# A gated cross-attention block: the small attention's probabilities turned by DMA as fp16 halves, and a new plan of a batch

**Profiler page.** The page is one execution under the profiler, slowest core; times in us unless marked ns, Lnnn a source line. Parts: engine busy times, 40 slices in busy tenths (PEclk is TensorE's granted clock), DMA queues, the critical chain, the costliest instruction groups (busy, mean ns, idle before and its releaser), DMA issues.

```text
span 1398.8 us, 34572 instructions
## 1 busy us (share of the span) xinstructions
PE 1265.0 (90%) x14472; PEld 912.5 (65%) x14472; DVE 1034.4 (74%) x1762; ACT 818.2 (58%) x1476; POOL 661.4 (47%) x555
## 2 busy tenths in 40 slices
PE   6789798989999999999998989899999999889998
PEld 4366576766666666667675767676666666557776
DVE  5797777768686868596868687786868685866776
ACT  1346466665666565666565656656665666555664
POOL 3135355454544554444444545445354454544654
PEclk9799999999999999999999999999999999999999
DMA  6204303030313030302112030303031200010000
GB/s 162 62 2 111 78 13 76 13 75 13 76 12 76 12 76 12 71 11 50 35 32 56 13 76 13 76 13 76 13 76 13 60 13 15 1 26 2 8 8 13
DMA packets 122277, 57.27 MB, mean 41 GB/s; under 512 B 108262, under 2 KB 117706, under 8 KB 122122
## 3 DMA queue, kind: packets, MB, share of 16 engines
q1 hardware_dynamic: 122122, 55.07, 17.5%
HBM read 15.38 MB, written 0.82 MB: 12 GB/s over the span
## 4 chain that ended last, share of the span: by engine, by line
PE 59%; DVE 20%; ACT 11%; DMA 5%; issue 4%; POOL 0%; SPq 0%; ACTq 0%; DVEq 0%; POOLq 0%
PE psum L755 13%; DVE p_lo L430 9%; PE psum L736 7%; PE psum L835 7%; PE psum L737 6%; PE psum L738 6%; DMA cT_both<-c_new 5%; PE psum L771 4%; DVE mx L1281 3%; PE psum L867 3%; ACT p_hi L964 3%; PE psum L783 3%; ACT p_hi L959 2%; ACT p L963 2%; PE psum L889 2%
## 5 line engine op out<-in xcount | busy, mean ns | idle before, releaser
L430 POOL TENSOR_TENSOR p_lo<-p,p_hi 128x768 f16<-128x768 f32 (+1 forms) x144 | 273.7, 1905 | 412.8 <-ACT p_hi L959 261.5
L1281 DVE TENSOR_REDUCE mx<-psum 128x1 f32<-128x512 f32 (+1 forms) x585 | 355.0, 651 | 70.6 <-PE psum L835 66.6
L958 ACT ACTIVATE p<-psum 128x768 f32<-128x768 f32 (+1 forms) x256 | 214.0, 836 | 276.7 <-PE psum L738 276.7
L430 DVE TENSOR_TENSOR p_lo<-p,p_hi 128x768 f16<-128x768 f32 (+1 forms) x240 | 326.3, 1359 | 28.6 <-ACT p_hi L959 25.5
L755 PEld LDWEIGHTS psum<-c_both,p_hi 128*128 128x128 f16 x4992 | 283.1, 99 | 88.9 <-issue 31.6
L755 PE MATMUL psum<-c_both,p_hi 128*128 128x97 f16 (+1 forms) x4992 | 326.1, 207 | 5.5 <-ACT acc_sb L974 5.4
L736 PE MATMUL psum<-qk_hi,cT_both 97*128 97x384 f16 (+1 forms) x768 | 259.7, 338 | 30.1 <-ACT p_hi L959 19.4
L737 PE MATMUL psum<-qk_lo,cT_both 96*128 96x384 f16 (+1 forms) x768 | 258.5, 337 | 0.0
L738 PE MATMUL psum<-qk_hi,cT_both 96*128 96x384 f16 (+1 forms) x768 | 256.3, 334 | 0.0
L835 PE MATMUL psum<-cT_both,qk_hi 96*128 96x512 f16 (+1 forms) x585 | 201.9, 371 | 30.7 <-DVE mx L1281 14.3
L963 ACT ACTIVATE p<-psum 128x384 f32<-128x384 f32 (+1 forms) x256 | 130.0, 508 | 151.0 <-PE psum L738 151.0
(11 more groups left out here) (201 smaller groups left out, 2082.2 us busy)
## 6 DMA issues: line engine op xcount, KB each, us to landing
c_both<-c_new SPq DMA_DIRECT2D x16, 768.0 KB, 4.0
ctx_nat<-in_ctx_dram SPq DMA_DIRECT2D x16, 528.0 KB
aT<-a_new SPq DMA_TRANSPOSE x64, 2.9
wg<-in_L_ffn_e_gate_dram SPq DMA_DIRECT2D x1, 1024.0 KB, 5.5
wu<-in_L_ffn_e_up_dram SPq DMA_DIRECT2D x1, 1024.0 KB, 7.9
wd<-in_L_ffn_e_down_dram SPq DMA_DIRECT2D x8, 128.0 KB, 5.1
out_dram<-x SPq DMA_DIRECT2D x4, 200.0 KB
x<-in_x_dram SPq DMA_DIRECT2D x1, 600.0 KB
```

The source lines that it names most:

```text
L430: engine.tensor_tensor(p_lo[0:m, i % 3, 0:w], p32[0:m, i % 3, 0:w], p_hi[0:m, i % 3, 0:w], ALU.subtract).then_inc(lo_made(b, i)[0], 1)
L958: a(to32, src, ACT.Exp, scale=DH ** -0.5)
L1281: v.tensor_reduce(mx[:, rt, part:part + 1], bank[:, 0:w], AX.X, ALU.max)\
```

**Starting point.**

| | before |
|---|---|
| median of 3 runs | 1397.75 us (1396.24 to 1400.17) |
| profiled execution | 1400.51 us, span 1398.8 us |
| PE (matmul) busy | 1265.0 us, 90% |
| DVE (VectorE) busy | 1034.4 us, 74% |
| ACT (ScalarE) busy | 818.2 us, 58% |
| POOL (GpSimd) busy | 661.4 us, 47% |
| DMA, mean | 41 GB/s |
| granted TensorE clock | 0.98 of full speed |

**Reference program.**

```python
def _L0_ffn_ref(X, norm1_w, ...):
    ...
    h = rmsnorm(X, norm1_w)
    q = (h @ wq).reshape(B, S, N_HEADS, D_HEAD)
    k = (h @ wk).reshape(B, S, N_HEADS, D_HEAD)
    v = (h @ wv).reshape(B, S, N_HEADS, D_HEAD)
    scores = jnp.einsum('bshd,bthd->bhst', q, k) * scale
    attn = jax.nn.softmax(scores, axis=-1)
    ctx = jnp.einsum('bhst,bthd->bshd', attn, v).reshape(B, S, d)
    X = X + ctx @ wo
    ...
x = x + jnp.tanh(g_xattn[0]) * _L0_xattn_ref(_layernorm(x, axis=-1), ctx_768, ...)
x = x + jnp.tanh(g_ffn[0]) * _L0_ffn_ref(_layernorm(x, axis=-1), ...)
```

**Patch.** The exponentials of the small attention are written as an fp16 high half (ScalarE, straight from the scores) and an fp32 copy; GpSimd subtracts for the low half. Both exponents are shifted by the logarithm of 1024. Four DMA transposes per batch (two halves of the heads, high and low) turn tiles of 128x128, so the buffers are padded to 128. The values are split in fp16 halves as well, and the product takes three fp16 passes per head. The `f` units of a batch go from 17 to 11, `pT_both` shares its bytes with `kbd`, and the places of the units, of `LO_POOL`, of the `p` units (now 3 to 21) and of the split of the context (now places 18 and 19 of the batch before) change.

```diff
-    for n, i in enumerate((0, 0, 1, 1)):
+    for n, i in enumerate((0, 1, 2, 3)):
         plan[i].append(("q", n))
-    plan[7].append(("y1", 0))
+    plan[6].append(("y1", 0))
...
-    for n, i in enumerate((9, 10, 11, 12, 13, 14, 13, 14, 15, 16, 15, 16, 17, 18, 19, 20, 23)):
+    for n, i in enumerate((8, 9, 11, 11, 12, 12, 17, 18, 19, 20, 23)):
         plan[i].append(("f", n))
...
-    CTX_AT, NORM1_AT, ACC0_AT, NORM2_AT = 0, 7, 14, 22
-    LO_POOL = (5, 7, 9, 11, 13, 16, 18, 20, 22)
+    CTX_HI_AT, CTX_LO_AT, NORM1_AT, ACC0_AT, NORM2_AT = 18, 19, 6, 14, 22
+    LO_POOL = (4, 5, 8, 9, 10, 16, 18, 20, 22)
...
-    F_LOAD = {0: .3, 1: 2.1, 6: 0, 7: 0, 8: 0, 9: 0, 10: .4, 11: .4, 12: .4, 13: .4, 14: .3, 15: .3, 16: .3}
+    F_LOAD = {0: .3, 1: 2.4, 6: .4, 7: .4, 8: .3, 9: .3, 10: .3}
+    SELF_AT = {12: (0, 1), 13: (2, 3)}
...
-    share = {i: 0 for i in range(4, 21)}
+    share = {i: 0 for i in range(3, 22)}
...
-    plan[21].append(("m", 0))
+    plan[22].append(("m", 0))
...
+            def turn_probs(c):
+
+                for n, signal in enumerate((pt_in0, pt_in1)):
+                    sp.wait_ge(self_lo, c * 4 + 4)
+                    heads = slice(n * HALF, (n + 1) * HALF)
+                    for k in range(2):
+                        sp.dma_start_transpose(pT[k][:, heads, :], ex_16[k][:, heads, :].rearrange("p h t -> p (h t)")).then_inc(signal, 16)
...
                     ctx_made(b + 1, 1 - parity)
                     turn(b - 1, 1)
+                    turn_probs(b - 1)
                     turn(b, 0)
...
+            def self_rest(c, g4):
+
+                pool.wait_ge(exp_out, c * 4 + (g4 + 1))
+                heads = slice(4 * g4, 4 * g4 + 4)
+                g.tensor_tensor(ex_16[1][0:S, heads, 0:S], ex[:, g4, :, :], ex_16[0][0:S, heads, 0:S],
+                                ALU.subtract).then_inc(self_lo, 1)
...
                     if n == 0:
-                        pe.wait_ge(aux_free, free)
                         pe.wait_ge(ct_in, (b + 1) * 16)
+                    if part == 0 and rt % 3 == 0 and rt // 3 < 4:
+                        pe.wait_ge(aux_free, out_of(("q", rt // 3)))
...
-                elif n < 10:
-                    pe.wait_ge(exp_out, b * 4 + (n - 5))
-                    for k in range(4):
-                        t = tr(bank[0:S, k * S:(k + 1) * S], ex[:, n - 6, k, :], ident[0:S, 0:S])
-                elif n < 14:
-                    pe.wait_ge(pt_out, b * 4 + (n - 9))
-                    for k in range(4):
-                        t = mm(bank[0:S, k * (DS + 1):(k + 1) * (DS + 1)], pT[:, n - 10, k * S:(k + 1) * S],
-                               v9[:, 4 * (n - 10) + k, :], start=True, stop=True)
...
+                elif n < 8:
+                    pe.wait_ge((pt_in0, pt_in1)[n - 6], (b + 1) * 32)
+                    for h in range((n - 6) * HALF, (n - 5) * HALF):
+                        k = h % HALF
+                        for p, w in ((pT[0], v9[0]), (pT[0], v9[1]), (pT[1], v9[0])):
+                            t = mm(bank[0:S, k * (DS + 1):(k + 1) * (DS + 1)], p[0:S, h, 0:S], w[:, h, :],
+                                   start=(k == 0 and p is pT[0] and w is v9[0]), stop=(k == HALF - 1 and p is pT[1]),
+                                   skip_group_check=True)
...
             def self_exp(free, c, g):
                 act.wait_ge(aux_free, free + 1)
-                a(ex[:, g, :, :], ex[:, g, :, :], ACT.Exp, scale=DS ** -0.5).then_inc(exp_out, 1)
+                if c:
+                    act.wait_ge(pt_in1 if g > 1 else pt_in0, c * 32)
+                a(ex_16[0][0:S, 4 * g:4 * g + 4, 0:S], ex[:, g, :, :], ACT.Exp, bias=shift[:, 0:1], scale=DS ** -0.5)
+                a(ex[:, g, :, :], ex[:, g, :, :], ACT.Exp, bias=shift[:, 0:1], scale=DS ** -0.5).then_inc(exp_out, 1)
...
+                    if i == CTX_HI_AT and b + 2 < B:
+                        ctx_hi_parts(b + 2, kind, parity)
...
-                    f_inc(cp(v9[:, :, 0:DS], bank[0:S, 2 * P:3 * P].rearrange("p (h d) -> p h d", d=DS)), b, "v")
+                    vh = bank[0:S, 2 * P:3 * P].rearrange("p (h d) -> p h d", d=DS)
+                    f_inc(cp(v9[0][:, :, 0:DS], vh), b, "v", True)
+                    f_inc(tt(v9[1][:, :, 0:DS], vh, v9[0][:, :, 0:DS], ALU.subtract), b, "v_lo")
```

More of the change, by code:

```diff
@@ L65, in flamingo_kernel @@
     plan = {i: [] for i in range(UNITS)}
-    for n, i in enumerate((0, 0, 1, 1)):
+    for n, i in enumerate((0, 1, 2, 3)):
         plan[i].append(("q", n))
-    plan[7].append(("y1", 0))
+    plan[6].append(("y1", 0))
     plan[20].append(("y0", 0))
-    plan[7].append(("ln", 0))
-    plan[7].append(("xf", 0))
-    for n, i in enumerate((9, 10, 11, 12, 13, 14, 13, 14, 15, 16, 15, 16, 17, 18, 19, 20, 23)):
+    plan[6].append(("ln", 0))
+    plan[6].append(("xf", 0))
+    for n, i in enumerate((8, 9, 11, 11, 12, 12, 17, 18, 19, 20, 23)):
         plan[i].append(("f", n))
@@ L122, in flamingo_kernel @@
     NE = 4 * EU
-    CHAIN = {3: ["y1"], 4: ["ln"], 6: ["xf", 0], 7: [1], 8: [2, 3, 4, 5], 10: [6, 7], 11: [8, 9], 12: [10, 11], 13: [12, 13],
-             14: [14], 15: [15], 16: ["rs"], 18: ["h2", 16], 19: ["r"]}
+    CHAIN = {3: ["y1"], 4: ["ln"], 6: ["xf", 0], 7: [1], 8: [2, 3, 4, 5], 12: [6], 13: [7], 14: [8], 15: [9],
+             16: ["rs"], 18: ["h2", 10], 19: ["r"]}
     CHAIN.update({22 + 2 * n: [("ru", n)] for n in range(RT_UNITS)})
@@ L144, in flamingo_kernel @@
     TOTAL = END + sum(u[0] not in NO_BANK for u in LAST)
-    def by_act(u):
-        return u[0] == "f" and 6 <= u[1] < 10
     def numbered(units):
@@ L156, in numbered @@
             k += u[0] not in NO_BANK
-            free += u[0] not in NO_BANK and not by_act(u)
+            free += u[0] not in NO_BANK
         return at
@@ L169, in aux_base @@
     def aux_base(b, kind):
-        fixed = {"prep": (0, 0), "first": (AT_FIRST, AT_FIRST), "end": (END, END - 4 * (B - 2) - 4)}
-        return fixed.get(kind) or ((b - 1) * A + AT_LOOP, (b - 1) * (A - 4) + AT_LOOP)
+        fixed = {"prep": (0, 0), "first": (AT_FIRST, AT_FIRST), "end": (END, END)}
+        return fixed.get(kind) or ((b - 1) * A + AT_LOOP, (b - 1) * A + AT_LOOP)
     def batch_of(unit, b):
         return b + {"q": 1, "p": 1, "m": 1, "y0": 0}.get(unit[0], -1)
-    F_STEPS = ["stats", "aggr", "qT", "v", "mx0", "mx1", "mx2", "mx3", "rc0", "rc1", "rc2", "rc3",
+    F_STEPS = ["stats", "aggr", "qT", "v", "v_lo", "mx0", "mx1", "mx2", "mx3", "rc0", "rc1",
                "stats2", "aggr2"]
@@ L187, in flamingo_kernel @@
     SET_POOL = ["-1/2", "zero ident", "ident", "zero ident16", "ident16", "zero c_new", "ones c_new", "ones end",
-                "pad qk_hi0", "pad qk_hi1", "lnr0", "minus one", "pad p_hi", "pad p_lo", "mx", "ones v9", "ones mask",
+                "pad qk_hi0", "pad qk_hi1", "lnr0", "minus one", "pad p_hi", "pad p_lo", "mx", "ones v9", "zero v_lo", "zero ex_hi", "zero ex_lo", "shift", "ones mask",
                 "mask above", "head_mask", "zero a_new", "n1"] + [f"rank of {e}" for e in range(E)] + \
@@ L255, in flamingo_kernel @@
         qT = sb("qT", [D, S])
-        kbd = sb("kbd", [D, H, S])
-        v9 = sb("v9", [S, H, DS + 1])
+        v9 = [sb(f"v9{k}", [S, H, DS + 1], F16) for k in range(2)]
+        ex_16 = [sb(f"ex{k}", [P, H, P], F16) for k in range(2)]
+        shift = sb("shift", [S, 1])
         mx4 = sb("mx4", [S, 4, 4])
         ex = sb("ex", [S, 4, 4, S])
-        pT = sb("pT", [S, 4, GW])
+        pT_both = sb("pT_both", [P, 2, H, P], F16)
+        pT = [pT_both[:, k, :, :] for k in range(2)]
+        kbd = pT_both[:, :, :, :].rearrange("p k h t -> p (k h t)").bitcast(F32)[:, 0:H * S].rearrange("p (h s) -> p h s", s=S)
         s_rc = sb("s_rc", [S, H])
@@ L289, in flamingo_kernel @@
                  "aux_full", "aux_free", "hi_out", "max_step", "acc_rcp", "f_step", "pool_step",
-                 "exp_out", "pt_out", "lo_pool", "ctx_hi", "acc_norm", "w_split", "h_hi_out", "router_exp", "h_lo_out", "hid_hi_out", "hid_lo_out", "top", "gu_full", "silu_out", "hid", "down_full", "sum2",
+                 "exp_out", "pt_in0", "pt_in1", "self_lo", "lo_pool", "ctx_hi", "acc_norm", "w_split", "h_hi_out", "router_exp", "h_lo_out", "hid_hi_out", "hid_lo_out", "top", "gu_full", "silu_out", "hid", "down_full", "sum2",
                  "fin", "out_done", "ct_in", "c_in", "at_in", "x0_in", "wide_full", "wide_free"]
@@ L295, in flamingo_kernel @@
         aux_full, aux_free, hi_out, max_step, acc_rcp, f_step, pool_step = (sm[n] for n in names[16:23])
-        exp_out, pt_out, lo_pool, ctx_hi, acc_norm, w_split, h_hi_out, router_exp, h_lo_out, hid_hi_out, hid_lo_out, top, gu_full, silu_out, hid, down_full, sum2, fin, out_done, ct_in, c_in, at_in, x0_in, wide_full, wide_free = \
+        exp_out, pt_in0, pt_in1, self_lo, lo_pool, ctx_hi, acc_norm, w_split, h_hi_out, router_exp, h_lo_out, hid_hi_out, hid_lo_out, top, gu_full, silu_out, hid, down_full, sum2, fin, out_done, ct_in, c_in, at_in, x0_in, wide_full, wide_free = \
```

(64 more changed lines are left out.)

**Predicted.** TensorE was taken as the bound, busy 90% of the span where the change acts. From 1397.75 us, 32 us of TensorE work and 20 us of waits were subtracted, giving 1346 us, 80% range 1320 to 1374.

**After the run.** Change in run time: -1.8%.

The changed kernel takes 1373.65 us (1373.03 to 1374.38, median of 4), a ratio of 0.9821 to before with a 95% interval of 0.9802 to 0.984. That is 24 to 25 us less (24.1 against the 1397.75 us of before, 25.3 against the 1398.96 us of four runs of it timed beside the changed kernel), where 52 us less were forecast. The profiled execution has a span of 1372.7 us.

What follows compares the result with a forecast made beforehand.

Steps and rivals of the forecast that it cites:

- TensorE's work: Small attention on TensorE: fp32 transposes (1.4 us) and value products (2.8) replaced by 48 fp16 products (2.2); net 2.0 us a batch, 32 us.
- That this work counts nearly in full, whatever the places: Where the change acts, TensorE is busy 90% of the span, so small-attention work removed from it counts nearly in full.
- The moved waits: Later kbd products bear on 15 us, context halves made a batch earlier on 12 us; 20 of 27 us counted as gain.
- ScalarE trades four copies for four exponentials: Off the path, in each batch: ScalarE gives up four copies and takes four exponentials; no time was put on it.
- The strongest way to slower: Turned probabilities land after place 17, TensorE stands 4 to 5 us each batch: about 1405 to 1410 us; slower given 0.03.
- the 4 us allowed: Off the path: four DMA transposes of 128x1024 halves, each landing in perhaps 4 us.
- the 1 us allowed: Off the path: four subtractions of 100x400 on GpSimd, about 1 us each, with GpSimd 47% busy.

**Why the prediction was wrong.**

**The main cause, outright.** The change took 24 us off 1397.75 us and not 52, chiefly because its plan gives VectorE too many score maxima at places 3 to 5 of the 24 of a batch, and TensorE, which takes its work in one order, stops for them there. Nine of a batch's 39 maximum units stand there, where the old plan had six. With four of the 39 moved from places 3, 4, 5 and 10 to 6, 7, 8 and 9 and nothing else changed, the kernel took 1349.0 us instead of 1373.65. That is 24.6 us, against the 28 us by which the forecast of 1346 us missed (part of it may be time that the old plan lost too: its wait for maxima was 10.3 us in the middle). That 1349.0 lies near the forecast is in part luck, as TensorE there waits 14.3 us for the transposed output of the large attention and 17.8 us for ScalarE, which the forecast didn't have.

**TensorE's work: right.** The forecast took 2.0 us a batch, 32 us in all, off TensorE by moving the transposes to DMA and taking 48 fp16 products for 16 fp32 ones. Measured: TensorE is busy 29.3 us less, 1.9 us a batch in the middle, and the new products hold it 2.20 us a batch, as counted.

**That this work counts nearly in full, whatever the places: wrong.** With the new attention alone in the old plan the kernel took 1398.8 us, a ratio of 0.9989 (0.9971 to 1.0006) to before. In its middle batches TensorE was idle 11.9 us more than before, because its units met their producers sooner: the products with `kbd`, the head-masked keys of the small attention, waited 23.1 us and not 15.4, the score passes behind ScalarE's exponentials 19.2 us. Another 10.5 us or so of the freed work came back as longer work: in six of thirteen batches the granted clock fell to 0.50 behind the wait for `kbd` (0.99 over the middle, 1.00 before). At full clock such a batch took 73.5 us against 74.05, so 0.6 us of the 2.0 counted. With the new plan alone the kernel took 1390.3 us (ratio 0.9935), with both 1373.65 (0.9821); so in the new plan the new attention is worth at most 16.7 us of the 32 counted. Each of the two mixtures has a wait that neither kernel has as long (for `kbd`, 23.1 us; for the copies of the turned exponentials, 18.1 us), so they price the halves too low, and how much of the surplus (24 to 25 us together, about 9 and 2 us apart) is this was not separated. A busy share of 90% was read as "what is removed is gained", but each place of the batch has its own last wait.

**The moved waits, 20 of 27 us gained and 7 lost again to VectorE's maxima: wrong, and the step that failed most.** The waits named did go. In the middle the one for `kbd` fell from 15.4 us to 5.4 us (now felt by a `p` unit), the one for the turned context from 7.3 us to nothing, and a third that was not counted, for GpSimd's `p_lo`, from 13.3 us to nothing. But the sum of TensorE's idle time in a middle batch went only from 5.7 to 5.4 us, since two grew:

- the wait for VectorE's maxima, 10.3 to 29.2 us, the same 29.2 with the new plan and the old attention. The timeline of VectorE, GpSimd and TensorE in the changed kernel, places 3 to 5 of one batch (`L865` makes the scores of a maximum unit, `L1310` their maxima, `L429` is the subtraction for the low half of the exponentials):

```profile
586.42 0.94 DVE L429 TENSOR_TENSOR p_lo<-p,p_hi 128x768 f16<-128x768 f32 x1
...
587.29 1.78 DVE L1310 TENSOR_REDUCE mx<-psum 128x1 f32<-128x512 f32 x3
588.02 0.10 PEld L865 LDWEIGHTS psum<-cT_both,qk_hi 96*128 96x128 f16 x1 [1.00 <-DVE mx L1310]
588.03 0.39 PE L865 MATMUL psum<-cT_both,qk_hi 96*128 96x512 f16 x1 [0.85 <-DVE mx L1310]
588.61 1.63 POOL L429 TENSOR_TENSOR p_lo<-p,p_hi 128x768 f16<-128x768 f32 x1
588.99 2.07 DVE L429 TENSOR_TENSOR p_lo<-p,p_hi 128x768 f16<-128x768 f32 x1
590.99 3.47 DVE L1310 TENSOR_REDUCE mx<-psum 128x1 f32<-128x512 f32 x6
...
591.72 0.39 PE L865 MATMUL psum<-cT_both,qk_hi 96*128 96x512 f16 x1 [1.14 <-DVE mx L1310]
```

VectorE runs without a gap from 586.42 to 594.5, and TensorE twice has a score unit ready and no bank free, 0.85 and 1.14 us. One of the two subtractions takes 2.07 us where the other takes 0.94, while GpSimd runs its own. With the four units moved, the subtraction at this spot took 0.94 us too, while another took 1.68 us, and over the kernel the sum of these subtractions hardly changed (262.9 to 260.4 us). So how much of the crowding is the slow subtraction and how much the number of maxima was not separated.

- the wait for ScalarE at place 14, 16.6 us over the middle. Its timeline:

```profile
614.60 0.62 ACT L1011 ACTIVATE ex<-ex,shift 100x400 f16<-100x400 f32 x1
615.12 0.62 ACT L1012 ACTIVATE ex<-ex,shift 100x400 f32<-100x400 f32 x1
615.64 0.62 ACT L1011 ACTIVATE ex<-ex,shift 100x400 f16<-100x400 f32 x1
616.16 0.62 ACT L1012 ACTIVATE ex<-ex,shift 100x400 f32<-100x400 f32 x1
616.67 0.50 ACT L992 ACTIVATE p<-psum 128x416 f32<-128x416 f32 x1
```

The forecast held that ScalarE trades four copies for four exponentials, and in total it does (818 to 833 us busy). But the copies stood spread over places 13 to 16, and the eight exponentials stand in two places, so the large attention's exponentials start behind them. That this bunching is the cause is read from the order of the work; no run spread the exponentials. With the new plan and the old attention the waits behind the large attention's exponentials were only 5.6 us, but there TensorE waited 18.1 us for ScalarE's copies instead.

**The first two batches: not foreseen.** They got 7.3 us longer. In batch 1 TensorE stops for 9.0 us (4.7 before), as the context transpose of batch 2 is issued behind the expert weights. The weights' loads follow a row that the plan now sends one place later, and the first maximum unit, which needs that transpose, stands one place earlier. With the loads behind the transpose the stop was gone and the kernel took 1365.9 us, 7.8 us less. Batch 0's 5.2 us come with the plan as well (with the plan alone it took 85.3 us, against 77.6 before). Batch 0 before and after (stretch, its us; busy us and instructions of TensorE, its weight loads, VectorE, ScalarE, GpSimd; TensorE's granted clock; DMA share, GB/s):

```profile
51.90:129.50 77.60, 68.81 (x724) 47.39 (x725) 64.82 (x100) 39.95 (x69) 27.55 (x16) 0.92 0.04 8
52.00:134.80 82.80, 71.72 (x723) 48.96 (x724) 65.38 (x100) 41.62 (x72) 29.18 (x18) 0.87 0.03 6
```

TensorE is busy 2.9 us more with the same work, at a granted clock of 0.87 in place of 0.92, and idle 2.3 us more. What in the plan lengthens the waits and what lowers the clock there stays open.

**The strongest way to slower: did not happen.** It was that the turned probabilities land too late for the value products. No wait for them shows in the waits of TensorE, and the products start right behind the score passes (626.26, 626.44). A transpose lands 3.4 us after its issue, near the 4 us allowed. The price set on this case was also added up wrongly: a stop of 4 to 5 us in each of 16 batches is 64 to 80 us, and with 32 us saved that gives 1430 to 1446 us, not 1405 to 1410. The Trainium skill ("VectorE: DVE Perf Modes", The three transpose paths) puts one 128x128 bf16 transpose at 390 ns on TensorE and 1309 ns by DMA. Here four fp32 ones take 0.35 us on TensorE, start to start, and eight fp16 tiles land in 3.4 us by DMA. So the DMA route is the slower one here too, and takes work off TensorE only because nothing waits for it. GpSimd's subtractions ahead of it take 1.18 us each, near the 1 us allowed.

**What to carry to other kernels.**

When engines share one order of small units, price a change by place: list for each place what ends last there, before and after, and look at what the engine that gives buffers back has to do just then. Work taken from the busiest engine comes out as time only where no buffer or operand wait takes it up; here the attention and the places gave about 2 and 9 us alone and 25 us together. Look at the granted clock of both sides too: a stop that had grown from 1.2 to 1.8 us had a stretch at half clock behind it in six of thirteen batches. After such a change move the loads that were balanced by hand or by a table again: four units in other places gave as much as the change itself.

**What the runs showed of the hardware that was not expected.**

- VectorE's subtraction of 128x768 (fp32 and fp16 in, fp16 out) takes 0.94 to 0.96 us alone, and 2.07 us, in one place before even 3.90 us, where GpSimd had started first:

```profile
605.91 3.24 POOL L430 TENSOR_TENSOR p_lo<-p,p_hi 128x768 f16<-128x768 f32 x2
606.07 3.90 DVE L430 TENSOR_TENSOR p_lo<-p,p_hi 128x768 f16<-128x768 f32 x1
```

  The slow one ends 0.82 us after GpSimd's second has ended (609.97, 609.15), and the one of 2.07 us in the changed kernel 0.82 us after GpSimd's (591.06, 590.24). So do all of this shape that take over 1 us, 43 of 128 before and 14 of 112 after: each ends 0.81 to 0.82 us after a GpSimd instruction, as if it did nearly all of its work only then. GpSimd's own did not get longer in these pairs (1.63 us, and two in 3.24). The sum of VectorE's subtractions (all shapes, 240 of them) went from 326.3 us before to 262.9 us after. It was 264.9 us with the new plan alone, but with the new attention in the old plan, GpSimd's share at its old places, it was 260.6 us with the attention's first two units at places 8 and 9 and 301.9 us with them at 9 and 10, so it hangs on when the two engines meet and not on those places alone.

- A fp16 product of 9 columns with 100 columns of weights follows the next in 46 ns, about as a 97-column one with 128 columns of weights does (43 ns): the 9 columns of output make it no cheaper.
